# A graph network layer: the node chain spread over the groups, and four tiles without a gather in two chunks of three

## The edit

Four tiles go without a gather in 80 chunks instead of 40, and SyncE fetches 56 rows instead of 48. The turns of columns are set anew. `choose_halves` stands ahead of the first address load of its chunk. The steps of the node chain move: on VectorE the counts stand ahead of the second part of group 1's columns, the mean behind that group, the rest in groups 2, 3 and 4; on TensorE the products with `W_h` stand ahead of group 1's sum, the transposition behind group 4, and the output product in the next chunk behind its first edge products. The last chunk, which fills nothing, has a function of its own.

```diff
-PLAN = [int(c >= 4 and c % 3 == 0) for c in range(CHUNKS)]
-ROWS = 48
+PLAN = [int(c % 3 != 0 and c > 4) for c in range(CHUNKS)]
+ROWS = 56
...
-DVE_TURNS = ((40, 32, 32, 32, 32), (48, 44, 48, 44, 48))
-ACT_TURNS = ((40, 40, 36, 32, 20), (56, 52, 52, 44, 28))
+DVE_TURNS = ((40, 36, 32, 36, 32), (48, 48, 48, 48, 48))
+ACT_TURNS = ((36, 36, 32, 28, 20), (52, 48, 48, 40, 28))
...  ScalarE, chunk
-                exp_relu(c, par, 2, fills=fills, later=True)
+                exp_relu(c, par, 2, fills=fills)
+                exp_relu(c, par, 3, fills=fills, later=True)
                 if par == 0:
                     node_exp(k, nd, rows)
                 if fills:
-                    fill(c, 1 - par, 2)
-                exp_relu(c, par, 3, fills=fills, later=True)
+                    fill(c, 1 - par, 3)
+                exp_relu(c, par, 4, fills=fills, later=True)
                 if par == 0:
                     node_vT(k, nd, rows)
                 if fills:
-                    fill(c, 1 - par, 3)
-                exp_relu(c, par, 4, fills=fills)
+                    fill(c, 1 - par, 4)
...  VectorE, turn
                     listed = addresses(1 - par, e0, n)
-                    if j == 0:
-                        node_part(c, par, q)
-                    elif j == 1 and c >= RAW and par == 0 and q == 1:
-                        node_mean(c // 2 - 1, nd, loop_self, node_rows(c // 2 - 1)[1])
+                    if c >= RAW and par == 0:
+                        if (q, j) == (1, 1):
+                            node_counts(k, nd, loop_self, rows)
+                        elif (q, j) == (2, 0):
+                            node_first(k, nd, loop_self, rows)
+                        elif (q, j) == (3, 1):
+                            node_s(k, nd, rows)
                     copy_columns(c, 1 - par, q, e0, listed, ends=j == len(parts) - 1)
-                if c >= RAW and par == 0 and q == 1:
-                    node_first(c // 2 - 1, nd, loop_self, node_rows(c // 2 - 1)[1])
+                if c >= RAW and par == 0:
                     if q == 1:
-                        node_counts(k, nd, loop_self, rows)
-                    elif q == 3:
-                        node_s(k, nd, rows)
+                        node_mean(k, nd, loop_self, rows)
                     elif q == 4:
                         free_output(k)
                         node_out(k, k % 2, nd, rows)
...  VectorE, chunk
+                    message_sum(c, par, q)
+                    if q == 0:
+                        choose_halves(c, par)
+                    turn(c, par, q)
+                    message_out(c, par, q)
...  TensorE; edge_products is edge_group without its sum_group, node_second the two products with W_mean
+            def node_first(k):
+                r0, rows = node_rows(k)
+                node_linear(k, nd, rows, pairs[:, r0:r0 + rows])
+
+            def node_second(k, groups):
+                r0, rows = node_rows(k)
+                pe.wait_ge(acc_ok, groups)
+                node_sums(nd, rows, acc[0:D + 1, 2 * r0:2 * (r0 + rows)].rearrange("p (r two) -> p r two", two=2))
...  TensorE, chunk
-                edge_group(c, par, loads, 0)
-                edge_group(c, par, loads, 1)
+                edge_products(c, par, loads, 0)
+                if par == 1:
+                    node_out(k, nd, rows)
+                sum_group(c, par, 0)
+                edge_products(c, par, loads, 1)
                 if par == 0:
-                    node_first(k, c * CG)
+                    node_first(k)
+                sum_group(c, par, 1)
+                if par == 0:
+                    node_second(k, c * CG)
                 edge_group(c, par, loads, 2)
                 edge_group(c, par, loads, 3)
+                edge_group(c, par, loads, 4)
                 if par == 0:
                     node_vT(k, nd, rows)
-                edge_group(c, par, loads, 4)
-                if par == 0:
-                    node_out(k, nd, rows)
```

More of the change, by code:

```diff
@@ L985, in turn @@
                 parts = parts_of(c, q)
+                k = c // 2 - 1
+                rows = node_rows(k)[1] if c >= RAW else 0
                 for j, (e0, n) in enumerate(parts):
                     listed = addresses(1 - par, e0, n)
-                    if j == 0:
-                        node_part(c, par, q)
-                    elif j == 1 and c >= RAW and par == 0 and q == 1:
-                        node_mean(c // 2 - 1, nd, loop_self, node_rows(c // 2 - 1)[1])
-                    copy_columns(c, 1 - par, q, e0, listed, ends=j == len(parts) - 1)
-                if c >= RAW and par == 0 and q == 1:
-                    node_first(c // 2 - 1, nd, loop_self, node_rows(c // 2 - 1)[1])
[L996 to L1001, removed]
-                if par == 0:
-                    k = c // 2 - 1
-                    rows = node_rows(k)[1]
+                    if c >= RAW and par == 0:
[5 more added lines that the diff above has]
+                            node_s(k, nd, rows)
+                    copy_columns(c, 1 - par, q, e0, listed, ends=j == len(parts) - 1)
+                if c >= RAW and par == 0:
                     if q == 1:
-                        node_counts(k, nd, loop_self, rows)
-                    elif q == 3:
-                        node_s(k, nd, rows)
+                        node_mean(k, nd, loop_self, rows)
                     elif q == 4:
@@ L1011, in node_part, with chunk, last_chunk @@
                         node_out(k, k % 2, nd, rows)
-            def chunk(c, par, fills=True):
+            def chunk(c, par):
                 for q in range(CG):
[L1015 to L1023, removed]
+                    message_sum(c, par, q)
[3 more added lines that the diff above has]
+                    message_out(c, par, q)
+            def last_chunk(c):
+                k = c // 2 - 1
+                rows = node_rows(k)[1]
+                for q in range(CG):
+                    message_sum(c, 0, q, fills=False)
+                    if q == 0:
+                        choose_halves(c, 0)
+                    elif q == 2:
+                        node_counts(k, nd, loop_self, rows)
+                        node_mean(k, nd, loop_self, rows)
+                        node_first(k, nd, loop_self, rows)
+                    elif q == 4:
+                        node_s(k, nd, rows)
+                    message_out(c, 0, q, fills=False)
+                free_output(k)
+                node_out(k, k % 2, nd, rows)
             for c in range(RAW):
@@ L1042, in _ @@
             nc.vector.tensor_tensor(flag[:, 1:2], flag_f[:, :], late[0:1, :], ALU.add).then_inc(flag_ok, 1)
-            chunk(CHUNKS - 1, 0, fills=False)
+            last_chunk(CHUNKS - 1)
             dve.wait_ge(acc_ok, GROUPS - 1)
@@ L1158, in sum_group, with edge_products @@
                 last.then_inc(agg_ok, 1)
-            def edge_group(c, par, loads, q, first=False):
+            def edge_products(c, par, loads, q, first=False):
                 slot = (par + q) % 2
@@ L1180, in edge_group, with node_linear @@
                 last.then_inc(z_ok, 1)
+            def edge_group(c, par, loads, q, first=False):
+                edge_products(c, par, loads, q, first)
                 if not (first and q == 0):
                     sum_group(c, par, q, first)
-            def node_linear(k, w, rows, held, sums, summed):
+            def node_linear(k, w, rows, held):
                 pe.wait_ge(w.o, k + 1)
@@ L1188, in node_linear, with node_sums @@
                 mm(y_ps(rows), ones[:, 0:rows], b_h[:, :], start=False, stop=True)
-                pe.wait_ge(*summed)
+            def node_sums(w, rows, sums):
                 for b in range(2):
@@ L1192, in node_linear @@
                 last.then_inc(w.yz, 1)
-            def node_first(k, groups):
+            def node_first(k):
                 r0, rows = node_rows(k)
-                node_linear(k, nd, rows, pairs[:, r0:r0 + rows],
-                            acc[0:D + 1, 2 * r0:2 * (r0 + rows)].rearrange("p (r two) -> p r two", two=2), (acc_ok, groups))
+                node_linear(k, nd, rows, pairs[:, r0:r0 + rows])
[3 more added lines that the diff above has]
+                node_sums(nd, rows, acc[0:D + 1, 2 * r0:2 * (r0 + rows)].rearrange("p (r two) -> p r two", two=2))
             def node_vT(k, w, rows):
@@ L1234, in _ @@
             chunk(CHUNKS - 1, 0, (CHUNKS + 1) // 2)
+            node_out(TAIL - 1, nd, PAIR_ROWS)
             sum_group(CHUNKS, CHUNKS % 2, 0)
@@ L1246, in _ @@
                         mm(ps[0:D + 1, 2, :], S[:, 0, 0, :], hot_wide, start=True, stop=True).then_inc(slow_agg, 1)
-            node_first(TAIL, GROUPS)
+            node_first(TAIL)
+            node_second(TAIL, GROUPS)
             node_vT(TAIL, nd, PAIR_ROWS)
@@ L1252, in _ @@
                 with pe.Fori(0, CHUNKS) as m:
```

(4 more changed lines are left out.)

## The program it belongs to

```python
h = relu(layernorm(x))
msg = selu(concat(h[src], edge_attr) @ W1a + b1a) @ W1b + b1b        # one row of 64 per edge
mean = segment_sum(msg, dst) / max(count(dst), 1)
x + selu(concat(h, mean, u[0]) @ W2a + b2a) @ W2b + b2b              # one row of 64 per node
```

## Where the time went without the edit

| what | value |
|---|---|
| median of 3 runs | 3430.84 us (3430.09 to 3432.32) |
| the profiled execution, its own time | 3432.01 us |
| span of its profile | 3430.2 us |
| busy: TensorE, VectorE, ScalarE, GpSimd | 2597.5, 2430.1, 2832.5, 2564.5 us |
| chain that ended last, shares | VectorE 51%, TensorE 23%, issue 16% |
| of these, VectorE's copies of columns (L895) | 34% |
| granted TensorE clock | 0.509 of full speed |

### Profiler output for the unedited kernel

One profiled execution on the slowest core, in us unless ns is written; L12 is line 12 of the kernel. 1 busy time (PEld: TensorE's weight loads), 2 busy tenths in 40 slices (PEclk: granted clock), 3 DMA queues, 4 the chain that ended last, 5 costly groups with the idle time before them and its releaser, 6 DMA issues.

```text
span 3430.2 us, 101081 instructions
## 1 busy us (share of the span) xinstructions
PE 2597.5 (76%) x14370; PEld 2432.2 (71%) x14370; DVE 2430.1 (71%) x26483; ACT 2832.5 (83%) x24773; POOL 2564.5 (75%) x2724
## 2 busy tenths in 40 slices
PE   5877777777777777777777777777777777777777
PEld 4777777776777777777667777777767777777776
DVE  6677777776777777777777776777777777677775
ACT  5788888888888888888888888888888888888886
POOL 6777777777777777777777777777777777777775
PEclk8555555555555555555555555555555555555555
DMA  6333333333333333333333333333333333333332
GB/s 155 63 66 67 77 68 67 66 69 77 66 67 66 72 71 68 67 66 67 79 65 67 66 67 77 68 67 66 67 77 68 67 66 67 78 68 67 66 70 43
DMA packets 164930, 241.10 MB, mean 70 GB/s; under 512 B 82427, under 2 KB 111169, under 8 KB 156128
## 3 DMA queue, kind: packets, MB, share of 16 engines
q1 hardware_dynamic: 76926, 144.38, 19.0%
q0 software_dynamic: 86912, 89.17, 14.0%
q10 hardware_dynamic: 418, 1.08, 0.1%
HBM read 227.27 MB, written 7.12 MB: 68 GB/s over the span
## 4 chain that ended last, share of the span: by engine, by line
DVE 51%; PE 23%; issue 16%; DVEq 5%; ACT 5%; DMA 1%; SPq 0%; ACTq 0%
DVE ps L895 34%; PE ps L1157 8%; PE ps L1171 7%; DVEq L884 5%; DVE S L946 5%; DVE Z L941 4%; ACT ps L664 3%; DVE hot L930 2%; PE ps L1191 2%; DVE cols L905 1%; PE ps L1208 1%; PE ps L1178 1%; PE ps L1188 1%; DVE acc L915 1%; PE ps L1207 1%
## 5 line engine op out<-in xcount | busy, mean ns | idle before, releaser
L516 POOL DMA_INDIRECT G<-message_table,idx x2666 | 2516.1, 944 | 826.9 <-issue 788.4
L664 ACT COPY ps<-pairs 128x1 f32 x23224 | 2217.6, 152 | 196.0 <-issue 131.6
L895 DVE TENSOR_REDUCE ps<-pairs 128x1 f32 x23224 | 1530.4, 151 | 467.5 <-issue 461.7
L1171 PE MATMUL ps<-W_edge,ea 65*128 65x64 f32 x6250 | 1477.6, 423 | 2.9 <-DVE flag L1042 2.5
L1171 PEld LDWEIGHTS ps<-W_edge,ea 65*128 65x128 f32 x6250 | 1409.1, 333 | 20.0 <-issue 17.2
L1157 PE MATMUL ps<-hot,S 128*65 128x32 f32 x6250 | 796.8, 295 | 758.0 <-DVE acc L915 747.9
L1157 PEld LDWEIGHTS ps<-hot,S 128*65 128x65 f32 x6250 | 736.8, 228 | 843.7 <-DVE S L946 843.0
L671 ACT ACTIVATE E<-Z,ln_alpha 128x320 f32<-128x320 f32 x625 | 349.5, 559 | 350.1 <-DVE Z L941 345.4
L941 DVE TENSOR_TENSOR Z<-G,ps 128x320 f32<-128x320 f32 x615 | 292.3, 475 | 24.3 <-PE ps L1178 20.6
L946 DVE SCALAR_TENSOR_TENSOR S<-E,ps 128x320 f32<-128x320 f32 x625 | 298.5, 478 | 7.0 <-ACT ps L672 7.0
L672 ACT ACTIVATE ps<-Z 128x320 f32<-128x320 f32 x625 | 261.9, 419 | 0.0
(11 more groups left out here) (108 smaller groups left out, 699.6 us busy)
## 6 DMA issues: line engine op xcount, KB each, us to landing
ea<-edge_t SPq DMA_DIRECT2D x125, 800.0 KB
G<-message_table SPq DMA_DIRECT2D x5904, 0.2 KB
G<-message_table,idx POOLq DMA_INDIRECT x2666
x_sb<-half_of SPq DMA_DIRECT2D x166, 84.0 KB
x_sb<-half_of SPq DMA_DIRECT2D x80, 116.0 KB
sq<-x SPq DMA_DIRECT2D x62, 50.0 KB
out<-sq SPq DMA_DIRECT2D x61, 50.0 KB
idx<-src_t SPq DMA_DIRECT2D x125, 12.5 KB
```

The source lines that it names most:

```text
L516: pool.indirect_dma_start(dst_rows, None, table, bass.IndirectOffsetOnAxis(idx[part][:, tile:tile + 1], 0)).then_inc(signal, 16)
L664: last = nc.scalar.copy(act_ps[:, k:k + 1], pairs[:, held_at(value, PAIRS_AT, NODES // 2)])
L895: last = nc.vector.tensor_reduce(out=dve_ps[par][:, e:e + 1], in_=pairs[:, held_at(value, PAIRS_AT, NODES // 2)], op=ALU.add, axis=AX.X)
L1171: last = mm(z_ps(slot)[:, t * D:(t + 1) * D], ea[par][0:D + 1, e0:e0 + TILE], W_edge[:, :], start=True, stop=not (offloaded and (q, t) in ...
```

## Timing with the edit

Run time went up by 2.1%.

The changed kernel takes 3502.46 us (3499.98 to 3504.47) beside 3431.58 us for the kernel before: 71 us more, a ratio of 1.0206 (95% interval 1.0188 to 1.0224). The profiled execution took 3499.98 us, its span 3498.1 us; the granted clock of TensorE is 0.51, beside 0.509 before.

What follows compares the result with a forecast made beforehand. The prediction took VectorE to set the end, with GpSimd close behind. Its terms, -310 + 40 + 45 - 70 + 290 = -5 us, gave 3426 us, range 3378 to 3472.

Steps and rivals of the forecast that it cites:

- the sum itself: Whole kernel's change in time: -310 + 40 + 45 - 70 + 290 = -5 us, nearly a wash.
- The node chain: VectorE's waits for node means and node outputs, 310 us together, go, less 40 us that stay and 45 us given back.
- The wait of 1.9 us for the node outputs: On VectorE, some 1.9 us stay in each chunk that fills three tiles, 40 us in all.
- The 45 us for address loads: VectorE's removed waits had hidden address loads; 24-column parts without that cover idle 0.36 us, 45 us given back.
- The masks ahead of the loads: On VectorE, the masks' new place takes up most of 74.3 us of idle time, saving about 70 us.
- The columns: VectorE copies 3,372 more columns at 86 ns each, costing 290 us; ScalarE's waits should absorb its 764 more.
- The rival's reason: 48-column turns in four-tile chunks expose both parts' loads, 100 ns a column, about 3473 us; slower given 0.41.
- VectorE sets the end, GpSimd as a floor close behind: VectorE limits the kernel; GpSimd's 40 fewer gathers, 50 us, give nothing while VectorE is slower.
- the floor near 3380 us: GpSimd's gather pace, with 40 gathers fewer, limits the time near 3380 us, met if VectorE falls below that pace.

## Afterwards

### Why the prediction was wrong

The prediction was -5 us, nearly a wash at 3426 us, with 3472 us as its upper end; the time was 3502.46 us beside 3431.58 us, 71 us more. The main cause, measured: in the changed kernel VectorE sets the end, and the columns that it copies more cost it 281 us while the moved node chain and masks give back only 276 us; on this tie comes the clearing of the fourth tile's place in the gather buffer (the blanking, a memset of VectorE), which costs 65 us. With the clearing moved one group ahead the changed kernel took 3437.09 us, 4.5 us over the kernel before that ran beside it.

The step that failed most is the sum itself: it had no term for the clearing. A chunk with four tiles clears a place in the gather buffer in group 1, and the addition Z of that group waits for it. Twice as many chunks do so now. The clearing takes 0.11 us, but the first 24 addresses of the group load late, as they stand behind Z's wait in program order: the columns began 1.65 us after Z's start instead of 0.56 us. With the clearing one group ahead it was 0.75 us. That it is the wait which holds the loads is read from these starts; no run took the wait away alone.

In the kernel before this was hidden. There a chunk that clears always filled three tiles for the next one. In even chunks, where the wait for the node means stood in group 1, such a chunk took 27.75 us on average beside 27.68 us for one that doesn't clear. In odd chunks it took 22.75 beside 22.77 us: group 1 was longer (4.48 instead of 3.92 us), and the rest of the chunk gave it back. There the columns began late in every second group either way, 1.1 to 1.2 us after Z's start: in groups 1 and 3 with the clearing, in groups 2 and 4 without. In the changed kernel the wait that hid it in even chunks is gone, and odd chunks that fill four tiles have no late group behind the first without the clearing (medians of 0.56 to 0.59 us). Moving the clearing ahead shortened even chunks that have it by 0.8 to 0.9 us, odd ones by 0.97 us where they fill four tiles and by 0.37 us where they fill three.

That VectorE doesn't always load addresses ahead is the reading behind this. The Trainium skill, page "Perfetto Trace Analysis", section "DVE / Act Engine Instruction (TENSOR_ADD, Activation, etc)", has an instruction pushed into a wait queue, after which the sequencer is ready to decode the next one. The trace agrees in some 70% of groups 1 to 4, where the columns began within 0.7 us of Z's start, and not in group 1 of the chunks with the clearing (medians of 1.35 us where three tiles are filled and 1.60 us where four are); there the measurement decides.

The other steps, each against its own run:

- *The node chain*, 225 us less (waits of 310 us, less 40 that stay and 45 for address loads): right. With the clearing moved ahead in both, the old chain and masks took 3712.45 us (280.7 over before) and the new ones 3437.09 us (4.5 over), 276 us apart; less 44 us for the masks this is 232 us for the chain. The traces of these two runs bear it out: VectorE's idle time before the steps of the node chain, all together, fell from 386 to 154 us. The wait of 1.9 us for the node outputs that was to stay where three tiles are filled was there (1.88 us in one chunk, 47.5 us in all). The 45 us for address loads came out near by luck: the idle time ahead of the counts was 49.4 us, but 0.8 us in 60 places where 0.36 us was read from the trace, and a wait of 41.4 us for ScalarE, 0.6 us before, wasn't foreseen. The chain's gain shrinks to about 196 us where the clearing stands in group 1.
- *The masks ahead of the loads*, -70 us: the direction was right and the size off. With the masks put back alone the kernel took 3546.78 us, so they gain 44 us. Of the 110.0 us of idle time before the masks, 63 us reappeared before the columns behind them.
- *The columns*, +290 us: right in size by two errors. There are 3,544 more, not 3,372 (the turns of a three-tile chunk were added up wrongly), and each cost 79 ns with all that comes with it, not 86: 281 us. ScalarE got 592 more, not 764, by the same slip. No run changed its columns alone, so whether its waits took them in stays open; its share of the chain rose from 5% to 12%.
- *The rival's reason*, that four-tile chunks at 48 columns a group would expose more loads, isn't what happened: groups of 48 columns behind the first, without the clearing, took 5.3 to 5.6 us on average in odd chunks, beside 5.5 to 5.6 us for such groups before. The time that this rival named, 3473 us, came nearer to the measured one, but by luck.
- *VectorE sets the end, GpSimd as a floor close behind*: the floor near 3380 us was not reached, as the prediction said for the case that VectorE is the slower one. But in the kernel before GpSimd was at its own pace already: its gathers waited for VectorE in 79 gaps only, 28.6 us in all or 0.36 us each, little more than the 0.30 us that stand between any two gathers. So the node chain could not pay alone. With the plan of before put back in the changed kernel it took 3431.34 us, within 0.1% of the kernel before, and VectorE waited 112.3 us for gathers.

Together: 281 - 232 - 44 + 65 = 70 us, against 71 measured. The forecast for the same terms was 290 - 225 - 70 + 0 = -5. The measured terms are differences between the same few runs, so that they add up proves nothing by itself, and in another order the steps would have other prices: with the old chain the clearing costs 30 us instead of 65. The split of the 276 us takes the masks' 44 us, measured with the clearing in group 1, as the same without it.

### What to carry to other kernels

Freed time on the limiting engine is worth something only up to the next engine's pace: here GpSimd had no pause to give, so the 276 us had to be spent on moving work off it, and the price of that work (79 ns a column) ate them up. When a change makes a variant of a stage more frequent, list everything that variant does, the 0.1 us instructions too, and look at what stands behind their waits in program order. Where an engine loads registers between its instructions, see that a wait just ahead of a block of loads is met well before: here the same wait cost 65 us less with the clearing one group earlier.

### What the runs showed of the hardware

A clearing of 0.11 us, placed just ahead of the instruction that waits for it, cost 65 us over 80 chunks, 0.8 us each, beside the same clearing one group ahead; in the groups shown, the columns that need loaded addresses began 1.65 us after Z's start instead of 0.75 us. With it one group ahead, group 1 took 5.40 us in odd chunks that have and fill four tiles, beside 5.36 us in the changed kernel where nothing is cleared. The loads are slow enough to matter: between two parts of 24 columns, where the addresses of the second part are loaded, VectorE idled 0.95 us, between two of 16 columns 0.45 us. The gathers on GpSimd followed one another every 1.25 us wherever nothing held them, with 41% of the chain in the run with the plan of before. The mean granted clock of TensorE was 0.508 to 0.511 in every execution of every run, near the lower of its two levels (1.2 GHz), so it plays no part in the differences.
